# Fused attention and expert block on 8 cores: order of the last four heads, eight output units in head 15, output projection three tiles ahead

## Chip, cores and metric

The kernel runs on all 8 cores of one Trainium2 chip. Each core takes one of the 8 sequences and runs the same program; nothing is exchanged between cores. The metric is device time in microseconds (us) of the slowest core.

## What is computed

For each sequence of 2048 tokens of width 2048 (the reference, cut to what matters):

```python
x = x + attn(layernorm(x))      # 16 heads of 128, causal softmax, output weights W_O
x = x + ffn(layernorm(x))       # 8 experts of rank 64, the best one is taken per token

q, k, v = x @ W_Q[h].T, x @ W_K[h].T, x @ W_V[h].T
scores = where(causal, -1e9, q @ k.T / sqrt(128))
z = softmax(scores) @ v;  out = sum over h of z @ W_O[h].T

logits = x @ Wr.T + br;  probs = softmax(logits)
y = ((x @ A[e].T) @ B[e].T) / 64 of the expert e with the greatest logit, times its probability
```

## The kernel before

One hand-written program per engine; semaphores tie them together. Matmuls take bf16 and add up in float32. A tile is 128 tokens, so there are 16 tiles. Every engine runs its own list in order, and the lists are made from a few tables at the top of the file.

**Start.** The layer norm of x is transposed into `xnT` in SBUF, while V of head pair 0 and Q and K of head 0 are computed.

**Heads.** 256 steps, 16 for each of the 16 heads; step `seq` is head `seq // 16`, place k = `seq % 16`. The table `ORDER_A` (heads 0 to 13) or `ORDER_B` (heads 14 and 15, `LATE`) says which query tile a step takes. A tile t needs scores against (t+1)*128 keys: tiles 0 to 7 ("small") are one chunk of up to 1024 keys, tiles 8 to 15 ("big") two. The chunks rotate over three PSUM buffers `sc`, so the chunk n can be written only when the exponential of chunk n-3 is done (`scores`, L398). A step runs:

- TensorE: `scores`, then the units that `units_at` gives to this step, then a PV product if `PV_AT` names one.
- VectorE: `row_max(seq)` (the least of the negated scores), then `normalize(seq - 1)`: divide the rows by their sum, once ScalarE has written them.
- ScalarE: `exps(seq)`, then it takes the results of the units and of PV out of PSUM.
- SyncE: `p_turn(seq)`, a DMA transpose of the normalized rows into `pT`, `store_z`, and in heads 14 and 15 `late_loads`, one load per step.
- GpSimd: one weight load per step in heads 0 to 13, and the small operations of the second layer norm (`g_scale`).

**Units** are the work that fills TensorE beside the attention: a ("qk", head, idx) unit is one quarter of Q or K of the next head (16 matmuls of 512 columns, `qk_unit`), a ("v", pair, tile) unit is V of one tile for a pair of heads (16 matmuls of 256 columns, `v_unit`), and an ("o", i, dmc) unit is one quarter of the output projection of the i-th tile in the order `P3` (16 matmuls of 512 columns, `out_proj`). V of pair 7 is needed by heads 14 and 15, Q and K of head 15 by head 15. `PV_A`, `PV_B`, `PV_C` say how many steps after a head's start each pair of query tiles gets its PV product.

**Behind head 15.** For each i a round of the loop at the end of the TensorE block: three quarters of the output projection of tile i+2, `experts_in(i)` (router and first expert factor), the fourth quarter, `experts_turn(i)`, and `experts_out(i - 1)`. VectorE adds the projection to the residual tile `xt` (`o_evac`), collects the statistics (`g_stats`, `g_moments`), GpSimd works out mean and scale (`g_scale`), ScalarE applies them (`g_apply`), and SyncE transposes the result with a DMA into `gT` (`g_turn`), which `experts_in` reads. The residual tiles live in six buffers; GpSimd stores a finished tile and loads a later one into a free buffer.

Several late buffers lie on memory that earlier data still hold: `zin`, `faT`, `fbB` and the third and fourth `xt` on `xnT`, the fifth `xt` on the V weights, the first two on V, Q and K of head 14. So their loads wait for units to be done.

Of the kernel before, what the change touches and what calls it, by code (L numbers as in the profile page):

```python
# [29 lines left out]
ORDER_B = (7, 6, 8, 5, 9, 4, 10, 3, 11, 2, 12, 1, 13, 0, 14, 15)  # L30
PV_A = {7: 6, 0: 7, 6: 10, 1: 11, 5: 14, 2: 15, 4: 18, 3: 19}
PV_B = {3: 4, 4: 8, 2: 9, 5: 12, 1: 13, 6: 16, 0: 17, 7: 19}
PV_C = {3: 4, 4: 7, 2: 8, 5: 11, 1: 12, 6: 15, 0: 16, 7: 18}
# [3 lines left out]
          15: ((0, 0), (1, 0), (0, 1), (1, 1), (0, 2), (1, 2), (0, 3), (1, 3))}  # L37
QK_REST = ((0, 0), (0, 1), (0, 2), (0, 3), (1, 3), (1, 0), (1, 2), (1, 1))
V_SEQ = (10, 11, 0, 1, 2, 3, 4, 5, 6, 7, 8, 9, 12, 13, 14, 15)
# [3 lines left out]
Z_OUT = 120  # L43

# [27 lines left out]
def v_index(pair, tile):  # L72
    return V_SEQ.index(tile) if 1 <= pair <= 6 else tile


def v_need(pair, last):
    return 16 * pair + (16 if 1 <= pair <= 6 else last + 1)
# [45 lines left out]
def units_at(h, k):  # L123
    units = []
    if h == 15:
        if k in (0, 1, 5, 7):
            units.append(("qk", 15, {0: 4, 1: 5, 5: 6, 7: 7}[k]))
        elif k == 2:
            units.append(("v", 7, 15))
        elif k in (8, 10, 12, 14):  # L130
            units.append(("o", 0, k // 2 - 4))
    elif h == 14:
        tiles = {4: 8, 5: 9, 6: 10, 8: 11, 10: 12, 12: 13, 14: 14}
        if k < 4:
            units.append(("qk", 15, k))
        elif k in tiles:
            units.append(("v", 7, tiles[k]))
    else:
        if h == 13 and k % 2 == 0:
            units.append(("v", 7, k // 2))  # L140
# [30 lines left out]
def build_program():  # L171
# [16 lines left out]
    with es:  # L188
# [164 lines left out]
        def o_bank(i, dmc):  # L353
            if i == 0:
                return acc[bank_of[("o", 0, dmc)]][:, 0:512]
# [11 lines left out]
        def _(pe):  # L367
# [69 lines left out]
            def out_proj(i, dmc):  # L437
                n = 4 * i + dmc
                p = P3[i] // 2
                if i == 0:  # L440
                    b = claim(("o", 0, dmc))
                    freed[b] = (o_ev, n + 1)
                    if dmc == 0:
                        pe.wait_ge(wo_ld, 16 * 64)
                elif n < 6:
# [36 lines left out]
            def experts_out(i, chunks):  # L482
                pe.wait_ge(ht_ev, i + 1)
                if i == 0:
                    pe.wait_ge(fb_ld, 128)
                    pe.wait_ge(z_ev, 128)
                for dmc in chunks:
# [53 lines left out]
            for dmc in range(4):  # L541
                out_proj(NT - 1, dmc)
# [8 lines left out]
        def _(dve):  # L551
# [144 lines left out]
            for seq in range(256):  # L696
                late = seq in (249, 251, 253, 255)
                if late:
                    o_evac(0, (seq - 249) // 2)
# [3 lines left out]
                if late:  # L703
                    g_stats(0, (seq - 249) // 2)
            normalize(255)
            g_moments(0)
            for dmc in range(4):
                o_evac(1, dmc)
                g_stats(1, dmc)
            g_moments(1)  # L710
            for t in range(NT - 3):
                for dmc in range(3):
                    o_evac(t + 2, dmc)
                    g_stats(t + 2, dmc)
                route(t)
                h_evac(t)
                o_evac(t + 2, 3)
                g_stats(t + 2, 3)
                g_moments(t + 2)
# [4 lines left out]
            for dmc in range(4):  # L724
                o_evac(NT - 1, dmc)
                g_stats(NT - 1, dmc)
            g_moments(NT - 1)
# [12 lines left out]
        def _(act):  # L740
# [86 lines left out]
            for t in range(NT):  # L827
# [3 lines left out]
                if t == NT - 4:  # L831
# [3 lines left out]
        def _(pool):  # L835
# [113 lines left out]
            for h in range(14):  # L949
                for k in range(16):  # L950
# [194 lines left out]
```

## Time and profile before

| | us |
|---|---|
| median of 3 runs (lowest, highest) | 1337.75 (1336.03, 1338.8) |
| the profiled execution, its own time | 1343.59 |
| its span on the slowest core (core 7) | 1342.0 |
| spans of the other cores | 1330.1 to 1337.9 |

The span is the time from the first to the last instruction of one core; the profiled execution's own time is 1.6 us more. A profile row of the form "start, duration, engine, line, operation" comes from one engine; the square bracket behind it is the time in which that engine was idle just before, and what released it. The engines are PE (TensorE), PEld (its weight loads), DVE (VectorE), ACT (ScalarE), POOL (GpSimd) and SPq (SyncE's queue, on which DMAs are issued). PEclk is the granted TensorE clock as a share of 2.4 GHz.

### The profile page before, as it was taken

Reading aid. Unit: us, or ns where it says so; the run is one execution under the profiler, and the core shown is the slowest. Engines: PE = TensorE matmul, PEld = TensorE weight load, DVE = VectorE, ACT = ScalarE, POOL = GpSimd, SP = SyncE. Lnnn points to the kernel's source line nnn. Section 1 sums busy time; section 2 is a strip of 40 time slices with the busy share of each in tenths; the row PEclk is TensorE's granted clock in tenths of the full one; section 3 lists DMA queues with packets and bytes.
Section 4 is the critical chain, followed back from the end, with each engine's and each line's share of the span. In section 5 each row is a group of like instructions: output and inputs, shape, how many; then the busy total and the mean of one; then the engine's idle time right before and its main releaser. Section 6 shows DMA issues by size and latency. Waiting matters only on the chain.

```text
span 1342.0 us, 26094 instructions; the slowest of 8 cores (1330.1 to 1342.0 us)
## 1 busy us (share of the span) xinstructions
PE 1274.8 (95%) x7936; PEld 758.4 (57%) x7936; DVE 801.9 (60%) x2014; ACT 575.3 (43%) x1218; POOL 251.7 (19%) x522
## 2 busy tenths in 40 slices
PE   1899999999999999999999998998899999999998
PEld 1655666566666666666666654555545455555555
DVE  4734666666666666666666667565674454545545
ACT  2544555555555555555555555555542111101110
POOL 1221212121121111112112101100002223323222
PEclk9999999999999999999999999999999999999999
DMA  9996999999999999999999868965987768687764
GB/s 246 288 171 75 134 138 130 129 144 123 147 140 132 134 133 143 132 134 138 131 147 126 134 112 137 127 106 112 169 164 155 161 135 171 157 154 125 141 126 141
DMA packets 408486, 192.65 MB, mean 144 GB/s; under 512 B 342016, under 2 KB 391936, under 8 KB 406304
## 3 DMA queue, kind: packets, MB, share of 16 engines
q1 hardware_dynamic: 358400, 117.92, 53.2%
q0 software_dynamic: 49952, 73.07, 36.4%
q8 instruction: 69, 1.13, 0.4%
q14 instruction: 65, 0.53, 0.2%
HBM read 121.21 MB, written 28.87 MB: 112 GB/s over the span
## 4 chain that ended last, share of the span: by engine, by line
PE 80%; DMA 9%; DVE 4%; issue 3%; ACT 2%; SPq 1%; POOL 0%; DVEq 0%; ACTq 0%; POOLq 0%
PE acc L393 29%; PE acc L382 14%; PE sc L455 14%; PE acc L430 7%; PE sc L413 7%; DMA pT<-pbig 2%; PE sc L467 2%; PE acc L491 2%; PE sc L491 2%; DMA pT<-psmall 2%; PE sc L471 2%; DMA gT<-gb 2%; ACT pbig L780 2%; DMA xst<-x 2%; DMA wqk<-wk 1%
## 5 line engine op out<-in xcount | busy, mean ns | idle before, releaser
L393 PE MATMUL acc<-xnT,wqk 128*128 128x512 bf16 x2048 | 466.2, 381 | 3.6 <-DMA wqk<-wk 3.4
L393 PEld LDWEIGHTS acc<-xnT,wqk 128*128 128x128 bf16 x2048 | 199.5, 98 | 231.9 <-issue 9.7
L780 ACT ACTIVATE pbig<-sc,nmx 128x1024 bf16<-128x1024 f32 (+7 forms) x256 | 234.8, 924 | 67.0 <-DVE nmx L612 46.8
L382 PE MATMUL acc<-wvp,xnT 128*128 128x256 bf16 x2048 | 247.9, 275 | 3.5 <-DMA xnT<-xnb 3.2
L382 PEld LDWEIGHTS acc<-wvp,xnT 128*128 128x128 bf16 x2048 | 199.7, 99 | 56.9 <-issue 15.1
L599 DVE TENSOR_REDUCE negm<-sc 128x1 f32<-128x896 f32 (+5 forms) x196 | 134.8, 688 | 158.4 <-PE sc L413 158.0
L455 PE MATMUL sc<-woT,zin 128*128 128x512 bf16 x900 | 204.0, 379 | 0.0
L413 PE MATMUL sc<-kT,qT 128*128 128x512 bf16 (+3 forms) x640 | 161.3, 348 | 15.1 <-ACT pbig L780 13.2
L455 PEld LDWEIGHTS sc<-woT,zin 128*128 128x128 bf16 x900 | 87.9, 98 | 102.5
L752 ACT ACTIVATE vs<-acc 128x256 bf16<-128x256 f32 x128 | 49.0, 383 | 218.4 <-PE acc L382 218.2
L430 PE MATMUL acc<-pT,vs 128*128 128x256 bf16 x1024 | 133.5, 273 | 8.1 <-DMA pT<-pbig 4.7
L610 DVE TENSOR_REDUCE negm<-sc 128x1 f32<-128x1024 f32 x112 | 136.7, 1221 | 0.6
L430 PEld LDWEIGHTS acc<-pT,vs 128*128 128x128 bf16 x1024 | 98.7, 98 | 37.5 <-issue 16.5
L635 DVE TENSOR_TENSOR xt<-sc,xt 128x512 f32<-128x512 f32 x60 | 41.4, 690 | 129.0 <-PE sc L455 129.0
L780 ACT ACTIVATE psmall<-sc,nmx 128x256 bf16<-128x256 f32 (+7 forms) x128 | 94.9, 742 | 46.6 <-DVE nmx L603 34.4
L628 DVE TENSOR_SCALAR pbig<-pbig,rinv 128x1920 bf16<-128x1920 bf16 (+7 forms) x128 | 81.5, 636 | 14.3 <-DVE rinv L623 0.9
L413 PEld LDWEIGHTS sc<-kT,qT 128*128 128x128 bf16 x640 | 56.3, 98 | 53.3 <-issue 24.1
L788 ACT ACTIVATE gb<-xt,nmr,rstd 128x2048 bf16<-128x2048 f32 x16 | 33.5, 2093 | 123.2 <-POOL nmr L857 123.2
L864 POOL DMA_DIRECT2D wqk<-wq x60 | 31.7, 529 | 214.2 <-ACT pbig L780 125.5
L793 ACT ACTIVATE expl<-lg,lmn 128x8 f32<-128x8 f32 x16 | 4.8, 300 | 147.2 <-DVE lmn L656 147.2
L853 POOL TENSOR_TENSOR vare<-mv,epsv 128x1 f32<-128x1 f32 x16 | 3.0, 189 | 330.1 <-DVE mv L647 330.1
L864 POOL DMA_DIRECT2D wqk<-wk x56 | 30.0, 536 | 181.2 <-ACT pbig L780 156.0
(89 smaller groups left out, 1233.5 us busy)
## 6 DMA issues: line engine op xcount, KB each, us to landing
xst<-x SPq DMA_DIRECT2D x15, 1024.0 KB, 16.0
out<-xt POOLq DMA_DIRECT2D x60, 256.0 KB, 4.0
xt<-x POOLq DMA_DIRECT2D x52, 256.0 KB, 11.2
woT<-wo POOLq DMA_DIRECT2D x64, 128.0 KB, 6.2
wqk<-wq POOLq DMA_DIRECT2D x60, 128.0 KB, 4.7
zd<-zs SPq DMA_DIRECT2D x120, 64.0 KB, 4.2
wvp<-wv POOLq DMA_DIRECT2D x56, 128.0 KB, 4.9
wqk<-wk POOLq DMA_DIRECT2D x56, 128.0 KB, 5.2
```

What stands on the lines that cost most here:

```text
L382: mm = pe.matmul(acc[b][:, 0:256], xnT[:, j, dc, c:c+128], wvp[pair % 2][:, dc, :], start=(dc == 0), stop=(dc == DC-1))
L393: mm = pe.matmul(acc[b][:, 0:512], wqk[:, n % 3, dc, :], xnT[:, j, dc, :], start=(dc == 0), stop=(dc == DC-1))
L413: mm = pe.matmul(sc[n % 3][:, o:o+k1-k0], qT[h % 2][:, tile*128:(tile+1)*128], kT[h % 2][:, k0:k1], start=True, stop=(k1 < keys or h not i ...
L430: pe.matmul(acc[b][:, 0:256], vs[(h // 2) % 2][:, blk, e0:e0+128], blocks[:, blk, :], start=(blk == 0), stop=False)
L455: mm = pe.matmul(o_bank(i, dmc), z, woT[:, h, dmc*512:(dmc+1)*512], start=(h == 0), stop=(h == NH-1))
L491: mm = pe.matmul(y_bank[dmc], hmT[:, i % 2, q, :], fbB[:, q, dmc*512:(dmc+1)*512], start=(q == 0), stop=(q == 3))
L599: then_own(dve.tensor_reduce(negm[:, r, 0:1], sc[n % 3][:, 0:o], axis=AX.X, op=ALU.min))
L610: then_own(dve.tensor_reduce(negm[:, r, 2:3], sc[n % 3][:, 0:1024], axis=AX.X, op=ALU.min))
L628: dve.tensor_scalar(rows, rows, rinv[:, q:q+1], None, op0=ALU.mult).then_inc(s_nrm, 1)
L752: act.activation(vs[pair % 2][:, tile, :], acc[bank_of[("v", pair, tile)]][:, 0:256], AF.Copy).then_inc(v_ev, 1)
L780: act.activation(p_rows(seq)[:, beg:end], sc[n % 3][:, 0:end-beg], AF.Exp, bias=nmx[:, seq % 4:seq % 4 + 1], scale=-1.0, accum_out=sums[:, ...
L864: pool.dma_start(out=wqk[:, n % 3, 4*q:4*q+4].rearrange("p c e -> p (c e)"), in_=src[n // 2, :, 512*q:512*q+512]).then_inc(wqk_ld[n % 3], 16)
```

## The change

- `ORDER_B` is another order of the tiles in heads 14 and 15; some big tiles now follow each other. `PV_B` and `PV_C` move PV products one to three steps later.
- The V units of pair 7 (16 of them) stood at head 13 (8), head 14 (7), head 15 (1). The table `V7_AT` now puts five into head 12, three into head 13 and eight into head 14, in the order `V_SEQ`.
- The eight QK units of head 15 stood at steps 0 to 3 of head 14 and 0, 1, 5, 7 of head 15. `QK15_AT` puts five into head 14 (k = 0, 2, 7, 11, 13) and three into head 15 (k = 0, 2, 4).
- Head 15 takes eight output units instead of four (`O_AT`): both of the first tiles. Behind head 15 the projection runs three tiles ahead of the experts instead of two.
- The loads of heads 14 and 15 are put at other steps. The third residual tile is loaded at steps 5 to 8 of head 15 instead of after step 15; the fourth and fifth by GpSimd from step 12 of head 15, instead of after the first transpose of the second layer norm. In the loop GpSimd loads tile i+5 right after it stored tile i-1, into the same buffer.
- ScalarE applies the last layer norm one round later in its own list (`t == NT - 3`).

The tables show little of the order that results. At three places it stands here as the engines get it.

The first place is TensorE at the start of head 12, from its first scores on (L413 before, L414 after: scores; L382, L383: a V unit; L393, L394: a QK unit; L430 with L433, and L431 with L434: a PV product; `wvp_52` are the V weights). Before:

```order
L413 MATMUL sc<-kT_59,qT_57 128x512 x4
L413 MATMUL sc<-kT_59,qT_57 128x256
L393 MATMUL acc<-xnT,wqk 128x512 x16
L413 MATMUL sc<-kT_59,qT_57 128x512
L413 MATMUL sc<-kT_59,qT_57 128x384
L413 MATMUL sc<-kT_59,qT_57 128x512 x2
```

After:

```order
L414 MATMUL sc<-kT_59,qT_57 128x512 x4
L383 MATMUL acc<-wvp_52,xnT 128x256 x16
L414 MATMUL sc<-kT_59,qT_57 128x256
L394 MATMUL acc<-xnT,wqk 128x512 x16
L414 MATMUL sc<-kT_59,qT_57 128x512
L414 MATMUL sc<-kT_59,qT_57 128x384
L414 MATMUL sc<-kT_59,qT_57 128x512 x2
L383 MATMUL acc<-wvp_52,xnT 128x256 x16
```

A V unit now stands between the scores of steps 0 and 1, and another behind those of step 2.

The second place is TensorE in the middle of head 15 (L455 and L456 with `woT`: an output unit; L417 and L418: the causal mask added by a matmul). Before, steps 9 and 10:

```order
L413 MATMUL sc<-kT_60,qT_58 128x256
L417 MATMUL sc<-maskU,idb 128x128
L430 MATMUL acc<-pT_68,vs_62 128x256 x11
L433 MATMUL acc<-pT_68,vs_62 128x128
L413 MATMUL sc<-kT_60,qT_58 128x512 x3
L413 MATMUL sc<-kT_60,qT_58 128x256
L417 MATMUL sc<-maskU,idb 128x128
L455 MATMUL acc<-woT,zin 128x512 x15
L455 MATMUL acc<-woT,z_55 128x512
```

After, steps 11 and 12:

```order
L414 MATMUL sc<-kT_60,qT_58 128x512 x3
L414 MATMUL sc<-kT_60,qT_58 128x256
L418 MATMUL sc<-maskU,idb 128x128
L456 MATMUL acc<-woT,zin 128x512 x15
L456 MATMUL acc<-woT,z_55 128x512
L414 MATMUL sc<-kT_60,qT_58 128x256
L418 MATMUL sc<-maskU,idb 128x128
L456 MATMUL acc<-woT,zin 128x512 x15
L456 MATMUL acc<-woT,z_55 128x512
L431 MATMUL acc<-pT_68,vs_62 128x256 x11
L434 MATMUL acc<-pT_68,vs_62 128x128
```

Where a small step had only its scores, it now has an output unit too.

The third place is the end of ScalarE's list (L788, L789: `g_apply`; L793, L794: the router's exponential). Before:

```order
L788 ACTIVATE gb_63<-xt1_70,nmr_87,rstd_86 128x2048
L793 ACTIVATE expl_95,sume_96<-lg_93,lmn_94 128x8
L788 ACTIVATE gb_63<-xt2_71,nmr_87,rstd_86 128x2048
L788 ACTIVATE gb_63<-xt3_72,nmr_87,rstd_86 128x2048
L793 ACTIVATE expl_95,sume_96<-lg_93,lmn_94 128x8 x3
```

After:

```order
L789 ACTIVATE gb_63<-xt1_70,nmr_87,rstd_86 128x2048
L794 ACTIVATE expl_95,sume_96<-lg_93,lmn_94 128x8
L789 ACTIVATE gb_63<-xt2_71,nmr_87,rstd_86 128x2048
L794 ACTIVATE expl_95,sume_96<-lg_93,lmn_94 128x8
L789 ACTIVATE gb_63<-xt3_72,nmr_87,rstd_86 128x2048
L794 ACTIVATE expl_95,sume_96<-lg_93,lmn_94 128x8 x2
```

The last normalization now stands behind the exponential of the fourteenth tile's router.

The diff, cut to its core:

```diff
-ORDER_B = (7, 6, 8, 5, 9, 4, 10, 3, 11, 2, 12, 1, 13, 0, 14, 15)
+ORDER_B = (7, 6, 9, 8, 5, 11, 4, 10, 12, 2, 3, 13, 1, 14, 0, 15)
-PV_B = {3: 4, 4: 8, 2: 9, 5: 12, 1: 13, 6: 16, 0: 17, 7: 19}
-PV_C = {3: 4, 4: 7, 2: 8, 5: 11, 1: 12, 6: 15, 0: 16, 7: 18}
+PV_B = {3: 5, 4: 9, 2: 10, 5: 12, 1: 13, 6: 17, 0: 18, 7: 19}
+PV_C = {3: 4, 4: 7, 2: 10, 5: 12, 6: 14, 1: 15, 0: 17, 7: 18}
+O_AT = (6, 7, 8, 10, 11, 12, 14, 15)
+V7_AT = (192, 194, 196, 204, 206, 210, 212, 218, 225, 227, 228, 229, 230, 232, 233, 239)
+QK15_AT = (224, 226, 231, 235, 237, 240, 242, 244)
...
@@ tensor, behind head 15
-            out_proj(1, 0)
-            out_proj(1, 1)
+            out_proj(2, 0)
             pv(126)
-            out_proj(1, 2)
+            out_proj(2, 1)
             pv(127)
-            out_proj(1, 3)
+            out_proj(2, 2)
+            out_proj(2, 3)
             for i in range(NT - 3):
-                out_proj(i + 2, 0)
-                out_proj(i + 2, 1)
-                out_proj(i + 2, 2)
+                out_proj(i + 3, 0)
+                out_proj(i + 3, 1)
+                out_proj(i + 3, 2)
                 experts_in(i)
-                out_proj(i + 2, 3)
+                out_proj(i + 3, 3)
                 experts_turn(i)
                 if i:
                     experts_out(i - 1, range(4))
-            for dmc in range(4):
-                out_proj(NT - 1, dmc)
...
@@ scalar
-                if t == NT - 4:
+                if t == NT - 3:
                     g_apply(NT - 1)
...
@@ gpsimd
+            pool.wait_ge(qk_mm, qk_count(15, 7))
+            pool.wait_ge(v_mm, 128)
+            at_step(15, 12)
+            for q in range(4):
+                xt_load(3, q)
             g_scale(0)
+            for q in range(4):
+                xt_load(4, q)
             g_scale(1)
+            for q in range(4):
+                load_z(2, q)
             pool.wait_ge(g_T[0], 16)
             for q in range(4):
-                xt_load(3, q)
-            for q in range(4):
-                load_z(2, q)
-            for q in range(4):
-                xt_load(4, q)
+                xt_load(5, q)
...
-                if i % 2 and i // 2 + 3 < 8:
+                if i % 2 == 0 and i // 2 + 3 < 8:
...
                     for q in range(4):
                         store(i - 1, q)
-                    if i + 4 < NT:
+                    if i + 5 < NT:
                         for q in range(4):
-                            xt_load(i + 4, q)
+                            xt_load(i + 5, q)
...
@@ sync, late_loads: n = 16 * (h - 14) + k
-                if 5 <= n < 9:
-                    load_fa(n - 5)
-                elif 9 <= n < 13:
-                    load_z(0, n - 9)
+                if 6 <= n < 10:
+                    xt_load(0, n - 6)
+                elif 10 <= n < 13:
+                    load_fa(n - 10)
                 elif 13 <= n < 17:
-                    xt_load(0, n - 13)
+                    load_z(0, n - 13)
                 elif 17 <= n < 21:
                     xt_load(1, n - 17)
                 elif 21 <= n < 25:
-                    load_z(1, n - 21)
+                    xt_load(2, n - 21)
                 elif 25 <= n < 29:
-                    load_fa(n - 21)
-                elif n == 31:
-                    for q in range(4):
-                        xt_load(2, q)
+                    load_z(1, n - 25)
+                elif n >= 29:
+                    load_fa(n - 26)
```

## Rows read from the trace of the kernel before

**Rows 1.** The page: busy time by engine.

```profile
PE 1274.8 (95%) x7936; PEld 758.4 (57%) x7936; DVE 801.9 (60%) x2014; ACT 575.3 (43%) x1218; POOL 251.7 (19%) x522
```

**Rows 2.** Timeline of TensorE, heads 12 and 13: idle times in square brackets.

```profile
797.10 0.54 PE L413 MATMUL sc<-kT,qT 128*128 128x512 bf16 x2 [0.61 <-ACT pbig L780]
798.20 0.59 PE L413 MATMUL sc<-kT,qT 128*128 128x512 bf16 x2 [0.56 <-ACT pbig L780]
...
822.75 0.59 PE L413 MATMUL sc<-kT,qT 128*128 128x512 bf16 x2 [0.75 <-ACT pbig L780]
835.86 1.57 PE L430 MATMUL acc<-pT,vs 128*128 128x256 bf16 x11 [1.96 <-DMA pT<-pbig]
856.96 0.92 PE L430 MATMUL acc<-pT,vs 128*128 128x256 bf16 x7 [0.21 <-issue]
```

**Rows 3.** Timeline of TensorE, heads 14 and 15: first, last and longest idle times.

```profile
927.38 0.94 PE L413 MATMUL sc<-kT,qT 128*128 128x512 bf16 x3 [1.45 <-ACT pbig L780]
...
937.92 0.59 PE L413 MATMUL sc<-kT,qT 128*128 128x512 bf16 x2 [2.34 <-ACT pbig L780]
...
969.64 1.35 PE L430 MATMUL acc<-pT,vs 128*128 128x256 bf16 x7 [2.35 <-DMA pT<-psmall]
...
1005.38 0.59 PE L413 MATMUL sc<-kT,qT 128*128 128x512 bf16 x2 [1.18 <-ACT pbig L780]
```

**Rows 4.** Timeline of the loop: a wait for `gT`, the stores of two successive rounds.

```profile
1052.81 1.96 PE L467 MATMUL sc<-faT,gT 128*128 128x264 bf16 x16 [1.61 <-DMA gT<-gb]
...
1253.33 2.22 POOL L913 DMA_DIRECT2D out<-xt  x4 [0.45 <-DVE xt L688]
...
1274.41 2.21 POOL L913 DMA_DIRECT2D out<-xt  x4 [0.45 <-DVE xt L688]
```

**Rows 5.** Timeline of the end: ScalarE's last normalization and two waits of TensorE.

```profile
1312.59 2.10 ACT L788 ACTIVATE gb<-xt,nmr,rstd 128x2048 bf16<-128x2048 f32 x1 [15.40 <-POOL nmr L857]
...
1316.57 0.38 PE L478 MATMUL sc<-idb,hm 128*128 128x128 bf16 x4 [1.57 <-DVE hm L673]
...
1318.23 3.57 PE L467 MATMUL sc<-faT,gT 128*128 128x264 bf16 x16 [0.41 <-DVE hmT L682]
```

**Rows 6.** Busy time in a stretch: PE, PEld, DVE, ACT, POOL, then clock, DMA share, GB/s.

```profile
960.00:980.00 20.00, 16.42 (x96) 9.40 (x95) 10.73 (x24) 8.55 (x21) 0.00 (x0) 0.91 1.10 193
```

**Rows 7.** Timeline of TensorE: a V unit, one at half clock, and a QK unit.

```profile
928.21 1.91 PE L382 MATMUL acc<-wvp,xnT 128*128 128x256 bf16 x16
929.96 1.15 PE L430 MATMUL acc<-pT,vs 128*128 128x256 bf16 x9
...
939.07 3.42 PE L382 MATMUL acc<-wvp,xnT 128*128 128x256 bf16 x16
...
951.64 3.62 PE L393 MATMUL acc<-xnT,wqk 128*128 128x512 bf16 x16
955.09 1.58 PE L430 MATMUL acc<-pT,vs 128*128 128x256 bf16 x13
```

**Rows 8.** Timeline of VectorE: row minima of two big tiles, one output eviction.

```profile
936.26 0.16 DVE L592 TENSOR_TENSOR nmx<-negm 128x1 f32<-128x1 f32 x1
...
941.94 0.16 DVE L592 TENSOR_TENSOR nmx<-negm 128x1 f32<-128x1 f32 x1
...
985.97 0.69 DVE L635 TENSOR_TENSOR xt<-acc,xt 128x512 f32<-128x512 f32 x1 [1.29 <-PE acc L455]
```

**Rows 9.** Transposes into `pT`, heads 14 and 15: first and last issue, then issue to landing.

```profile
L1008 SPq DMA_TRANSPOSE pT<-pbig x17: 1228/1572/3366, 899.1 to 1011.8; - x17
...
DMA to landing us min/median/max: 2.3/4.0/6.8
```

**Rows 10.** Issue to landing in the loop, core 7: stores, `xt` loads, transposes into `gT`.

```profile
DMA to landing us min/median/max: 2.4/5.9/12.9
DMA to landing us min/median/max: 6.1/11.2/14.2
DMA to landing us min/median/max: 5.7/14.3/15.5
```

More of the change, by code:

```diff
@@ L36 @@
           14: ((0, 0), (0, 1), (0, 2), (0, 3), (1, 1), (1, 2), (1, 0), (1, 3)),
-          15: ((0, 0), (1, 0), (0, 1), (1, 1), (0, 2), (1, 2), (0, 3), (1, 3))}
+          15: ((0, 0), (0, 1), (1, 1), (1, 0), (0, 2), (1, 2), (0, 3), (1, 3))}
 QK_REST = ((0, 0), (0, 1), (0, 2), (0, 3), (1, 3), (1, 0), (1, 2), (1, 1))
+O_AT = (6, 7, 8, 10, 11, 12, 14, 15)
+V7_AT = (192, 194, 196, 204, 206, 210, 212, 218, 225, 227, 228, 229, 230, 232, 233, 239)
+QK15_AT = (224, 226, 231, 235, 237, 240, 242, 244)
 V_SEQ = (10, 11, 0, 1, 2, 3, 4, 5, 6, 7, 8, 9, 12, 13, 14, 15)
@@ L43 @@
 Z_OUT = 120
+Z_FREE = 3
 def order_of(h):
@@ L72, in v_index @@
 def v_index(pair, tile):
-    return V_SEQ.index(tile) if 1 <= pair <= 6 else tile
+    return V_SEQ.index(tile) if pair else tile
 def v_need(pair, last):
-    return 16 * pair + (16 if 1 <= pair <= 6 else last + 1)
+    return 16 * pair + 1 + max(v_index(pair, tile) for tile in range(last + 1))
 def chunks_of(tile):
@@ L125, in units_at @@
     if h == 15:
[L126 to L131, printed above, removed]
-    elif h == 14:
[L133 to L137, printed above, removed]
-    else:
-        if h == 13 and k % 2 == 0:
-            units.append(("v", 7, k // 2))
+        if 240 + k in QK15_AT:
+            units.append(("qk", 15, QK15_AT.index(240 + k)))
+        elif k in O_AT:
+            units.append(("o", O_AT.index(k) // 4, O_AT.index(k) % 4))
+    elif h == 14:
+        if 224 + k in V7_AT:
+            units.append(("v", 7, V_SEQ[V7_AT.index(224 + k)]))
+        elif 224 + k in QK15_AT:
+            units.append(("qk", 15, QK15_AT.index(224 + k)))
+    else:
+        if 16 * h + k in V7_AT:
+            units.append(("v", 7, V_SEQ[V7_AT.index(16 * h + k)]))
         elif h < 12 and k % 2 == 0:
@@ L353, in o_bank @@
         def o_bank(i, dmc):
-            if i == 0:
-                return acc[bank_of[("o", 0, dmc)]][:, 0:512]
+            if i < 2:
+                return acc[bank_of[("o", i, dmc)]][:, 0:512]
             return sc[0][:, (dmc % 2) * 512:(dmc % 2) * 512 + 512]
@@ L439, in out_proj @@
                 p = P3[i] // 2
-                if i == 0:
-                    b = claim(("o", 0, dmc))
+                if i < 2:
+                    b = claim(("o", i, dmc))
                     freed[b] = (o_ev, n + 1)
-                    if dmc == 0:
+                    if n == 0:
                         pe.wait_ge(wo_ld, 16 * 64)
-                elif n < 6:
+                elif n < 10:
                     pe.wait_ge(s_exp, CHUNKS * NH - 2)
@@ L486, in experts_out @@
                     pe.wait_ge(z_ev, 128)
+                    pe.wait_ge(o_ev, 8)
                 for dmc in chunks:
@@ L696, in _ @@
             for seq in range(256):
-                late = seq in (249, 251, 253, 255)
+                late = seq - 241 in O_AT
+                n = O_AT.index(seq - 241) if late else 0
                 if late:
-                    o_evac(0, (seq - 249) // 2)
+                    o_evac(n // 4, n % 4)
                 row_max(seq)
@@ L703, in _ @@
                 if late:
-                    g_stats(0, (seq - 249) // 2)
+                    g_stats(n // 4, n % 4)
+                    if n == 3:
+                        g_moments(0)
+            o_evac(1, 3)
             normalize(255)
-            g_moments(0)
+            g_stats(1, 3)
+            g_moments(1)
             for dmc in range(4):
-                o_evac(1, dmc)
-                g_stats(1, dmc)
-            g_moments(1)
+                o_evac(2, dmc)
+                g_stats(2, dmc)
+            g_moments(2)
             for t in range(NT - 3):
                 for dmc in range(3):
-                    o_evac(t + 2, dmc)
-                    g_stats(t + 2, dmc)
+                    o_evac(t + 3, dmc)
+                    g_stats(t + 3, dmc)
                 route(t)
                 h_evac(t)
-                o_evac(t + 2, 3)
-                g_stats(t + 2, 3)
-                g_moments(t + 2)
+                o_evac(t + 3, 3)
+                g_stats(t + 3, 3)
+                g_moments(t + 3)
                 ht_evac(t)
@@ L723, in _ @@
                         y_evac(t - 1, dmc)
[L724 to L727, printed above, removed]
             for t in range(NT - 3, NT):
@@ L1024, in load_z @@
                     stored_z(p)
+                    sp.wait_ge(qk_mm, qk_count(15, Z_FREE))
                 h0, h1 = 4 * q, min(15, 4 * q + 4)
@@ L1030, in load_fa @@
                     sp.wait_ge(f_cast, 16 * 32)
-                    sp.wait_ge(qk_mm, qk_count(15, 3))
+                    sp.wait_ge(qk_mm, qk_count(15, 2))
                 sp.dma_start(out=faT[:, 2*q:2*q+2, :].rearrange("p c e -> p (c e)"),
@@ L1036, in load_fb @@
                 if q == 0:
-                    sp.wait_ge(qk_mm, qk_count(15, 5))
-                    sp.wait_ge(v_mm, 124)
+                    sp.wait_ge(qk_mm, qk_count(15, 7))
+                    sp.wait_ge(v_mm, 128)
                 sp.dma_start(out=fbB[:, q // 2, (q % 2)*1024:(q % 2)*1024+1024],
@@ L1096, in _ @@
                     late_loads(seq // 16, seq % 16)
+            load_fa(6)
+            load_fa(7)
             for t in range(NT):
```

## Prediction, made before the changed kernel ran

> **What bounds the kernel now.** I read the page first. TensorE is busy 95% of the span [rows 1]; the other engines matter only where they make it wait. The page belongs to core 7, the slowest; the next core's span ends 4.1 us below its 1342.0. Then I read TensorE's timeline for its idle times. The change does not reach what lies before head 12. What it can reach sits in three places.
>
> - Heads 12 and 13: ten idle times, 5.8 us in all. The reader is to see the first two, 0.61 and 0.56 us, where scores wait for an exponential to free a buffer, 0.75 us of the same kind later, 1.96 us for a transpose, and a last one of 0.21 us in head 13 [rows 2].
> - Heads 14 and 15: fourteen idle times from 927.4 to 1005.4, 14.1 us in all; the two longest are 2.34 us (scores wait for ScalarE) and 2.35 us (PV waits for a transpose) [rows 3].
> - The end: 1.61 us for the second `gT` [rows 4], then 1.57 and 0.41 us in the last round, because ScalarE was in the last normalization (1312.6 to 1314.7) when the router's exponential was wanted [rows 5].
>
> A fourth place is the clock. In 960 to 980 its mean is 0.91 [rows 6]. Right behind the idle times of 2.34 and 2.35 us TensorE runs at 1.2 instead of 2.4 GHz: the V unit at 939.07 takes 3.42 us where one takes 1.91 [rows 3, 7]. Core 7 has four such stretches after head 11 (behind the waits of 1.96, 2.34, 2.35 and 1.57 us), and each costs about what that V unit loses, 1.5 to 1.7 us.
>
> **Why TensorE waits in head 14.** A V unit takes 1.75 us of it and a QK unit 3.45 (from one start to the next) [rows 7]; an output unit has 16 matmuls of the same 512 columns, so 3.45 too. With three score buffers, the scores of a big tile wait for the exponential of the big tile before, and that for its row minimum. Two successive minima of big tiles stand 5.7 us apart [rows 8]: that is the chain's own pace late in the head. TensorE's work between two big tiles there is about 0.9 us of scores, 0.2 of the small tile's, 1.75 of the V unit and 1.1 of PV, some 4.1 us. The difference of 1.6 us is what the rows show as idle.
>
> **The change, part by part.** No matmul is added or removed; TensorE's busy time at full clock stays. Only idle time and clock can move.
>
> *Heads 12 and 13.* A V unit now stands between the scores of steps 0 and 1 of head 12, and more at its steps 2, 4, 12 and 14. 1.75 us of work covers the first 1.17 us, the small ones behind it and most of the 1.96 us. The 0.75 us stays, since step 8 has no V unit. Head 13 loses the V units of steps 0 and 8, so by the pattern of head 12 it gets 1.17 and 0.75 us. 5.8 becomes 0.75 + 1.17 + 0.75 = 2.7: a gain of 3.1 us.
>
> *Heads 14 and 15.* I laid the new order out by hand with these durations. In head 14 the work between big tiles is now, behind tile 10, 4.1 us; behind tile 12, 6.4 (two V units, two PVs); behind 13, 5.7; behind 14, 4.8. Against a pace of 5.7 to 6.6 us, with some start in hand from the first seven steps, I find waits of 0.2 us, and of 0.75 and 0.7 us at tile 15. In head 15 every interval but those of two steps has at least one unit of 3.45 us; four waits of 0.1 to 0.2 us are left. That is 2.3 us instead of 14.1. Each of the four added output units brings VectorE an eviction of 0.69 us [rows 8] and statistics over the same 128x512 values, for which I take as much: 5.5 us. VectorE is busy for 10.7 of the 20 us in head 15's row [rows 6]: covered, and if not, it would lengthen the chain of minima. One new wait is at the last PV, which needs the transpose of tile 15. Before, 5.8 us passed from the end of its scores (1005.4 + 0.6) [rows 3] to the issue of that transpose at 1011.8 [rows 9]; one eviction, one statistics and one more eviction now stand between (2.0), and it lands in 4.0 us: 11.8 us. TensorE has 10.9 us of work there (three output units, two PVs). 0.9 us. Further, the third, fourth and fifth `xt` (1 MB each) now load in head 15 beside the transposes: three PV products (one in step 14, the last two) have 3.4 to 6.5 us between normalization and use, and transposes landed in 2.3 to 6.8 us [rows 9]. From zero to 3 x 3.4 us; I take 2.0, as most stay near the median. Together 14.1 - 2.3 - 0.9 - 2.0 = 8.9 us gained.
>
> *Queues.* SyncE's list has the same DMAs but for the third `xt`, which moves from four behind step 15 to one a step at 5 to 8; its waits (all QK and V units done) are met at step 4. Each issue is short beside a step of 3 us or more. On GpSimd the fourth and fifth `xt` move from behind the first `gT` landing to step 12: nothing is queued behind them that is needed before head 15 ends.
>
> *Three tiles ahead.* `g_apply(t+2)` no longer waits for this round's statistics, so `gT` is ordered earlier in a round. At the start, five output units (17.25 us) stand between the last PV and the first `experts_in`, four before. The 1.61 us go. In the last round the exponential is no longer behind the normalization: 1.57 and 0.41 us go. The transposition of the last tile then starts later against its use; it has 8.9 us where it needs 5.7 with little traffic [rows 10]. Gain 3.6 us.
>
> *Clock.* Three of the four stretches at half clock go with their waits, one stays for the waits in head 13 and at the end of head 14: 3 x 1.6 = 4.8. The ends are 0 and 6.6. The Trainium skill (TensorE: Matmul & The Clock Gate, on the warm-up) says that where such stretches fall varies from run to run; by it none could be credited to the change for sure, and the sum would lose these 4.8 us (a rival below). I keep them, as each of the four here stands behind one of the long waits.
>
> *Sum.* 1343.6 - 3.1 - 8.9 - 3.6 - 4.8 = 1323.2, against the profiled execution. That execution is 5.8 us over the median of the runs, so it held something that they did not, and the half-clock stretches and the `gT` wait may be part of it. From the median, without the clock's term, the sum is 1337.75 - 15.6 = 1322.2. Between the two, and with a little for waits that I don't see, I take **1323.0**.
>
> **Rivals.**
>
> *The idle time only moves.* Two big tiles in a row fill the three buffers, and eight more VectorE operations stand in the chain. If half of the 14.1 us stayed instead of 5.2, it would be 1.9 us more, with one more half-clock stretch each in heads 14 and 15 3.2 more, and a pace of head 13 like head 12's over all of its steps 1 more: 1329. For it: before, the chain alone set the pace for 8 steps. Against it: between long waits TensorE gets up to 3.45 us more work per step.
>
> *The clock gives nothing back.* If as many half-clock stretches come as before, behind shorter waits, the 4.8 us are not gained: 1328. For it: waits of 0.7 and 1.2 us stay in heads 13 and 14. Against it: waits of 0.5 to 1.45 us have no such stretch behind them on core 7.
>
> *Transposes late in head 15.* GpSimd's two loads run while SyncE's transposes do. In the loop, where both meet, transposes land in 14.3 us [rows 10] instead of 4.0 [rows 9]. If the last three PVs saw this, they would wait some 10 us less the room of 3.4 to 6.5 each, partly at once: 8 us, so 1331. It decides from landings above 7 us. The Trainium skill (DMA: Bandwidth & Descriptors, on the descriptor generators) says that each DMA engine serves the queues of both kinds in turn; by it the transposes would get about half an engine and land in some 8 us (an estimate), and the sum would be 1327 instead. The trace agrees as far as transposes with loads beside them are the slow ones.
>
> *Slower: the ring of residual buffers.* This one ends above the time before. GpSimd now loads tile i+5 into the buffer that it has just stored, so it waits for the store to land, in each of ten rounds. The stores are issued as a round ends, and take 2.2 us to issue; the next ones come 21.1 us later [rows 4]. The loaded tile is used one round and one output unit after that end, at 21.1 + 3.5 = 24.6 us. Less 1.8 for the last store's issue and 2.2 for the four loads', 20.6 us are left for both landings, and 2.6 more before TensorE itself waits. The medians are 5.9 + 11.2 = 17.1, the longest 12.9 + 14.2 = 27.1 [rows 10]. If each round ran over by 2 us, it would be 20 us: 1343. For it: those longest values. Against: they come with a transpose, stores and loads issued at one time, and the transpose is now issued well before the stores. It decides from 23.2 us for the two landings.
>
> **How the numbers follow.** The forecast case (1317 to 1327) gets 0.66, the moved idle time 0.12, the clock alone 0.06, late transposes 0.06, the ring 0.06, and 0.04 a case in which nearly all idle time and all half-clock stretches go (1316 or less). The time is that of the first. The range runs from 1316 to 1333: it takes in the first four cases with the bounds above and leaves out the ring and the extreme. 0.2% is 2.7 us, about what a measurement of this kernel can tell from no change. All cases but the ring are faster, except a tail of the late transposes: faster 0.92, within 0.2% 0.03, slower 0.05.
>
> **What would show it.** In the changed profile TensorE's idle time from head 12 to the end of head 15 should be near 8 us instead of 20, with single waits below 2 us; the wait for `gT` in the second round gone; no wait for `hm` in the last full round, and the last normalization behind the exponential; one or two half-clock stretches after head 11 instead of four; no wait for `xt` loads on VectorE that TensorE feels. Waits of over 2 us for `pT` in the last steps of head 15, or idle time in every round of the loop, would make me wrong.

## The result and the profile after

| | before | changed |
|---|---|---|
| median of 7 runs, us | 1338.8 | 1330.9 |
| lowest and highest, us | 1336.0 to 1341.6 | 1321.0 to 1333.8 |
| the profiled execution's span, slowest core, us | 1342.0 | 1329.3 |

The ratio is 0.9919, 95% interval 0.9898 to 0.9940: 0.8% faster, clear of the 0.2% that a measurement of this kernel can tell. (The quotient of the two medians alone is 0.9941.) A second measurement on another chip gave 0.9927 (0.9904 to 0.9951). The changed kernel's runs spread over 12.8 us, those of before over 5.6. Executions in which the cores of one die ran at a clearly lower clock than the others are left out of every ratio.

The spans of the cores say more than the median. First the list of spans and clocks of the changed kernel:

```profile
core 0: 1321.4 us, clock 0.992
core 1: 1313.7 us, clock 0.997
core 2: 1329.3 us, clock 0.991
core 3: 1328.5 us, clock 0.995
core 4: 1314.0 us, clock 0.998
...
core 7: 1318.1 us, clock 0.995
```

Cores 1 and 4 end at 1314, cores 2 and 3 at 1329, on the same program. The metric takes the slowest. So the question is what those two do. Here are TensorE's waits from 980 us to the end, first of core 2, then of core 1 (waiting instruction, what released it, then us in total, number of waits, the longest):

```profile
PE acc L431 <- DMA pT<-pbig: 9.9, 1, 9.9
PE sc L456 <- DMA zin<-zd: 3.4, 1, 3.4
PE acc L456 <- DVE xt L635: 0.6, 1, 0.6
```

```profile
PE acc L431 <- DMA pT<-pbig: 3.3, 2, 1.7
```

The two long waits of core 2 stand just behind head 15. Core 2's timeline of TensorE shows the first output unit behind head 15, the last PV product, and the unit behind it:

```profile
1000.46 3.40 PE L456 MATMUL sc<-woT,zin 128*128 128x512 bf16 x15 [3.40 <-DMA zin<-zd]
...
1017.87 3.36 PE L431 MATMUL acc<-pT,vs 128*128 128x256 bf16 x15 [9.91 <-DMA pT<-pbig]
...
1021.13 4.30 PE L456 MATMUL sc<-woT,zin 128*128 128x512 bf16 x15
```

The last PV product waits 9.9 us for the transpose of tile 15. Its 15 matmuls take 3.36 us where core 1's take 1.80: TensorE is at 1.2 instead of 2.4 GHz. The stretch at half clock begins at 1012.7, inside the wait, and ends at 1022.9, so of its 10.2 us some 5.1 lie behind the wait and cost about 2.5 (an estimate: half of them). Two windows of core 2 show it, with the clock in the third column from the end:

```profile
1010.00:1020.00 10.00, 2.13 (x11) 1.55 (x12) 0.00 (x0) 0.00 (x0) 0.00 (x0) 0.64 0.83 159
1020.00:1030.00 10.00, 10.00 (x44) 4.72 (x43) 2.08 (x3) 4.35 (x3) 1.35 (x3) 0.85 0.46 87
```

The queues of core 2 before the wait, SyncE's and GpSimd's:

```profile
992.44 7.42 SPq L1014 DMA_TRANSPOSE pT<-pbig  x1
...
1002.52 4.83 SPq L1014 DMA_TRANSPOSE pT<-pbig  x1
```

```profile
985.37 2.14 POOL L908 DMA_DIRECT2D xt<-x  x4 [104.12 <-ACT psmall L781]
...
989.09 2.23 POOL L908 DMA_DIRECT2D xt<-x  x4 [0.22 <-issue]
...
1002.18 2.20 POOL L897 DMA_DIRECT2D zin<-zd  x4 [0.46 <-issue]
```

GpSimd issues the two residual tiles (`xt`) at 985.4 and 989.1, and its four loads of the third z block just as tile 15's transpose is issued. The transpose before that (7.42 us) holds SyncE's queue, and so the next ones are issued late. The transposes of the last steps land so (least, median, longest), core 2:

```profile
DMA to landing us min/median/max: 3.3/7.0/15.2
```

Before, 4.0 in the median and 6.8 at the longest [rows 9]. The wait of 3.4 us for `zin` is the second z block: its loads were issued from 978.5 to 990.5 and took up to 9.7 us.

The rest of the profile went as meant. TensorE's waits of core 2 from 785 to 985 us, where core 7 had some 20 us of idle time before in heads 12 to 15 [rows 2, 3]:

```profile
PE sc L414 <- ACT pbig L781: 3.0, 5, 1.2
PE acc L431 <- DMA pT<-pbig: 1.6, 2, 1.3
```

Over the eight cores, heads 12 and 13 have 3.0 to 4.1 us of idle time and heads 14 and 15 1.6 to 4.1. In the loop and in the last round TensorE has no wait; the 1.57 and 0.41 us [rows 5] and the 1.61 us [rows 4] are gone. And the loop's transfers have become short. Issue to landing on core 2, stores, `xt` loads, transposes into `gT`:

```profile
DMA to landing us min/median/max: 2.4/3.0/4.7
DMA to landing us min/median/max: 3.3/4.1/5.2
DMA to landing us min/median/max: 3.6/3.7/6.8
```

Medians of 3.0, 4.1 and 3.7 us stand in place of 5.9, 11.2 and 14.3 [rows 10]. One round of GpSimd's timeline shows what is different:

```profile
1257.11 2.22 POOL L914 DMA_DIRECT2D out<-xt  x4 [12.15 <-DVE xt L688]
1263.00 2.17 POOL L908 DMA_DIRECT2D xt<-x  x4 [3.67 <-DMA out<-xt]
```

The loads start only when the store has landed, and the round's transpose into `gT` is issued at 1251.3, well ahead of both. They no longer meet. Before, the round's store, transpose and loads went out at 1253.3, 1255.2 and 1255.6. No experiment took this apart from the rest of the change.

### The profile page after: what moved, and what is told of

Its sections match the earlier page's. It is cut to its first block, busy times and chain, and to the rows that moved or that the text cites. A ratio compares the mean times of both kernels' runs of the same rounds, so it can differ in the third digit from the quotient of the medians.

```text
span 1329.3 us, 26100 instructions; the slowest of 8 cores (1313.7 to 1329.3 us)
## 1 busy us (share of the span) xinstructions
PE 1269.8 (96%) x7936; PEld 758.4 (57%) x7936; DVE 801.9 (60%) x2014; ACT 574.1 (43%) x1218; POOL 252.2 (19%) x522
## 4 chain that ended last, share of the span: by engine, by line
PE 85%; DMA 6%; DVE 3%; ACT 2%; SPq 2%; issue 2%; DVEq 0%; POOL 0%; ACTq 0%; POOLq 0%
PE acc L394 29%; PE acc L383 15%; PE sc L456 14%; PE acc L431 8%; PE sc L414 8%; DMA pT<-pbig 3%; PE sc L468 2%; PE sc L472 2%; PE acc L493 2%; PE sc L493 2%; DMA xst<-x 2%; PE acc L456 2%; ACT pbig L781 1%; SPq L1014 1%; DMA wqk<-wk 1%
## 5 line engine op out<-in xcount | busy, mean ns | idle before, releaser
L394 PE MATMUL acc<-xnT,wqk 128*128 128x512 bf16 x2048 | 464.4, 380 | 3.0 <-DMA wqk<-wk 3.0
L394 PEld LDWEIGHTS acc<-xnT,wqk 128*128 128x128 bf16 x2048 | 199.2, 98 | 229.3 <-issue 5.9
L383 PE MATMUL acc<-wvp,xnT 128*128 128x256 bf16 x2048 | 247.0, 275 | 3.6 <-DMA xnT<-xnb 3.2
L383 PEld LDWEIGHTS acc<-wvp,xnT 128*128 128x128 bf16 x2048 | 199.2, 98 | 56.7 <-issue 15.1
L456 PE MATMUL sc<-woT,zin 128*128 128x512 bf16 x840 | 191.3, 380 | 3.4 <-DMA zin<-zd 3.4
L414 PE MATMUL sc<-kT,qT 128*128 128x512 bf16 (+3 forms) x640 | 159.3, 347 | 4.2 <-ACT pbig L781 3.1
L431 PE MATMUL acc<-pT,vs 128*128 128x256 bf16 x1024 | 134.2, 275 | 13.9 <-DMA pT<-pbig 12.2
L456 PEld LDWEIGHTS sc<-woT,zin 128*128 128x128 bf16 x840 | 82.3, 98 | 99.7 <-issue 4.7
L431 PEld LDWEIGHTS acc<-pT,vs 128*128 128x128 bf16 x1024 | 99.2, 98 | 44.6 <-issue 23.2
L635 DVE TENSOR_TENSOR xt<-sc,xt 128x512 f32<-128x512 f32 x56 | 38.7, 692 | 137.6 <-PE sc L456 137.6
L794 ACT ACTIVATE expl<-lg,lmn 128x8 f32<-128x8 f32 x16 | 4.8, 300 | 255.6 <-DVE lmn L656 255.6
L628 DVE TENSOR_SCALAR pbig<-pbig,rinv 128x1280 bf16<-128x1280 bf16 (+7 forms) x128 | 81.5, 636 | 14.3 <-DVE rinv L623 0.9
L414 PEld LDWEIGHTS sc<-kT,qT 128*128 128x128 bf16 x640 | 56.7, 98 | 39.6 <-issue 8.4
L908 POOL DMA_DIRECT2D xt<-x x52 | 28.0, 546 | 167.2 <-ACT psmall L781 104.1
L621 DVE TENSOR_TENSOR ssum<-sums 128x1 f32<-128x1 f32 x128 | 20.2, 158 | 63.7 <-ACT pbig L781 63.2
```

The costliest lines, as they stand in the source:

```text
L383: mm = pe.matmul(acc[b][:, 0:256], xnT[:, j, dc, c:c+128], wvp[pair % 2][:, dc, :], start=(dc == 0), stop=(dc == DC-1))
L394: mm = pe.matmul(acc[b][:, 0:512], wqk[:, n % 3, dc, :], xnT[:, j, dc, :], start=(dc == 0), stop=(dc == DC-1))
L414: mm = pe.matmul(sc[n % 3][:, o:o+k1-k0], qT[h % 2][:, tile*128:(tile+1)*128], kT[h % 2][:, k0:k1], start=True, stop=(k1 < keys or h not i ...
L431: pe.matmul(acc[b][:, 0:256], vs[(h // 2) % 2][:, blk, e0:e0+128], blocks[:, blk, :], start=(blk == 0), stop=False)
L456: mm = pe.matmul(o_bank(i, dmc), z, woT[:, h, dmc*512:(dmc+1)*512], start=(h == 0), stop=(h == NH-1))
L628: dve.tensor_scalar(rows, rows, rinv[:, q:q+1], None, op0=ALU.mult).then_inc(s_nrm, 1)
```

## Experiments

Theory X: the two residual tiles (2 MB) that GpSimd loads from step 12 on crowd the transposes. Theory Z: the third z block does, which GpSimd issues just ahead of tile 15's transpose. Theory S: SyncE's own loads in between do it alone. Ratios are against the kernel before on the same chip, with 95% intervals.

### Which load makes the last transpose late

`a1_xt34_late`: the fourth and fifth residual tile behind the last PV product.

```diff
             at_step(15, 12)
-            for q in range(4):
-                xt_load(3, q)
             g_scale(0)
-            for q in range(4):
-                xt_load(4, q)
             g_scale(1)
             for q in range(4):
                 load_z(2, q)
+            pool.wait_ge(pv_mm, 128)
+            for q in range(4):
+                xt_load(3, q)
+            for q in range(4):
+                xt_load(4, q)
             pool.wait_ge(g_T[0], 16)
```

> The changed kernel, with the fourth and fifth residual tile (2 MB, GpSimd) loaded only after the last PV product, all else as in the change. Theory X (these two loads beside the transposes make tile 15's transpose land 15 us after its issue on some cores): the longest wait of TensorE for pT at the last PV falls from 9.9 us to under 3 us on all cores, the slowest core's span falls to about 1317, time about 1319 us. Theory Z (the z load that GpSimd issues just ahead of that transpose does it): the wait stays at 8 us or more on some cores, time 1328 to 1333 us. Theory S (SyncE's own loads in between do it): as Z.

Ratio 0.9886 (0.9863 to 0.9909), 1323.3 us. The wait for `pT` at the last PV is at most 1.6 us on all cores. But the slowest core has a new one:

```profile
PE sc L468 <- DMA gT<-gb: 5.4, 1, 5.4
PE acc L431 <- DMA pT<-pbig: 0.8, 1, 0.8
```

The loads now meet the first transpose into `gT`, which the first router waits for: 0.9 to 5.4 us on six cores. So X holds for the wait itself, the size of the gain does not (1323 instead of 1319). The transpose of tile 14, which held SyncE's queue for 4.6 to 7.4 us in the changed kernel, holds it for 1.5 or 1.6 us here. Core 2:

```profile
993.67 1.52 SPq L1015 DMA_TRANSPOSE pT<-pbig  x1
```

`a2_z2_late`: only the third z block behind the last PV product.

```diff
             g_scale(1)
+            pool.wait_ge(pv_mm, 128)
             for q in range(4):
                 load_z(2, q)
```

> The changed kernel, with only GpSimd's load of the third z block moved behind the last PV product. Theory X: no change, a wait of 8 us or more on some cores, time 1328 to 1333 us. Theory Z: the wait falls under 3 us and the time to about 1319 us.

Ratio 0.9858 (0.9835 to 0.9881), 1320.0 us; once more, in `r_z2_late`, 0.9865 (0.9843 to 0.9888), 1322.6 us on a chip where the kernel before took 1341.3. Core 2's waits from 980 us to the end of the loop, in the first of the two:

```profile
PE acc L431 <- DMA pT<-pbig: 1.7, 1, 1.7
PE sc L456 <- DMA zin<-zd: 1.4, 1, 1.4
```

No core waits more than 1.7 us at the last PV. Theory Z's forecast (1319 us) came about, and its interval does not touch that of the change. Since either shift ends the long wait, X and Z are both too narrow: it takes the two residual tiles and the z block together. The transposes say what each does. The residual tiles alone still slow the transposes beside them: tile 14's lands in 6.1 to 10.5 us and holds the queue for 4.2 to 8.5 (3.5 or 3.6 us to land in `a1_xt34_late`). Core 2:

```profile
993.26 5.51 SPq L1015 DMA_TRANSPOSE pT<-pbig  x1
```

But tile 15's, without the z block beside it, lands in 5.8 to 6.6 us on every core, where it took 6.2 to 15.2. S falls as a cause by itself, as SyncE's loads were left as they were.

> The changed kernel with the third z block loaded behind the last PV product, once more, on the same chip as the changed kernel: ratio 0.986. If the first result came from the chip, it is 0.992.

`a3_all_late`: both shifts (`xt_load(3)`, `load_z(2)`, `xt_load(4)` behind `pool.wait_ge(pv_mm, 128)`).

> The changed kernel, with both loads of GpSimd (fourth and fifth residual tile and the third z block) behind the last PV product. Theories X and Z both: last PV waits under 2 us on all cores, time about 1318 us; the fourth residual tile lands some 11 us after its issue, which may cost TensorE up to 2 us at its first output unit. Theory S: waits of 8 us stay on some cores, time 1328 to 1333 us.

Ratio 0.9890 (0.9865 to 0.9914), 1325.4 us, 7 us more than the 1318 expected under X and Z. The last PV waits up to 1.8 us, as said. Waits of the first core:

```profile
PE sc L468 <- DMA gT<-gb: 8.9, 1, 8.9
```

Three blocks of loads go out from 1007.8 to 1014.2, and the first transpose into `gT` is issued at 1009.4. Its wait replaces the other one, with half-clock stretches of up to 10.2 us, which begin inside the wait. The expectation had priced the landing of the residual tile and not the transpose beside it.

### The order of SyncE's loads, and the place of the last PV

`a4_z1_first`: the changed kernel with `load_z(1, ...)` at steps 5 to 8 of head 15 and `xt_load(2, ...)` at 9 to 12.

> The changed kernel, with SyncE's loads of the second z block and of the third residual tile changed over in their order (z at steps 5 to 8 of head 15, the tile at 9 to 12). The wait of 2.3 to 3.4 us of TensorE for zin at the first output unit behind head 15 should go on all cores, for 2 to 3 us; the late transpose of tile 15 has less room then, as TensorE comes to the last PV earlier: theory X says that its wait grows by as much, so the time stays within 2 us of 1331 us. If zin was the cause of both, the time is about 1320 us.

Ratio 0.9921 (0.9893 to 0.9948), as the change. No core waits for `zin` any more, and the slowest one waits for `pT` instead:

```profile
PE acc L431 <- DMA pT<-pbig: 8.1, 2, 7.9
PE acc L431 <- DMA pT<-psmall: 3.8, 1, 3.8
```

The `zin` wait had only given the transposes time.

`a6_z2_late_z1_first` has both repairs.

> The changed kernel with both repairs: GpSimd's load of the third z block behind the last PV product, and SyncE's second z block ahead of the third residual tile. If the late z load is the cause of the long wait at the last PV, and the z order that of the wait before it, the two add up: no wait for zin behind head 15 (0.4 to 4.4 us with the first repair alone), waits for pT of 1 to 3 us, the slowest core's span about 1315.5, time about 1317.5 us, 2 to 3 us under the first repair alone (1320.0). If the wait for zin only gave the transposes time, the pT waits grow by as much and the time stays at 1320 us.

Ratio 0.9871 (0.9850 to 0.9892): not below `a2_z2_late`. The two don't add up. `zin` is never waited for, while the slowest core now waits 3.5 us for the transpose of tile 0, at the PV before the last.

`a7_and_pv_later` moves the last PV one output unit back as well.

```diff
             out_proj(2, 1)
-            pv(127)
             out_proj(2, 2)
+            pv(127)
             out_proj(2, 3)
```

> As the kernel with both repairs, and the last PV product stands one output unit (3.45 us) later. If the transposes of tiles 0 and 15 land 4 to 8 us after their issue, the last wait for pT (1 to 3 us) goes and 1 to 2 us are gained over it: about 1316 us. The second last PV keeps its own wait. A gT wait at the first router may take the place of it, since ScalarE's first normalization is queued behind the last PV's result and has one output unit less: then 0 us.

Ratio 0.9849 (0.9835 to 0.9863). The last PV waits nowhere; the one before it up to 3.4 us, as feared. A second measurement did not bear the size out:

> The kernel with both repairs and the later last PV, once more. If its waits add up as its profile showed (all cores at 1311.9 to 1319.8 us), it is 1 to 2 us under the kernel with the late z load alone, ratio 0.985; if the order of SyncE's loads does nothing for the slowest core, the two are the same within 0.2%.

It gave 0.9880 (0.9852 to 0.9908), with executions from 1323 to 1339 us, beside 0.9865 for the late z load alone. The two versions can't be told apart. The version to keep is the simplest, `a2_z2_late`: it beats both the kernel before and the change.

> The changed kernel once more, unchanged, beside the next two on one chip: ratio 0.992 as at first.

That run is the second measurement of the change given above: 0.9927, on the chip of `r_z2_late`, and again the intervals of the two do not touch.

### The parts in heads 12 to 15

`c1_v7_head13`, upon `a2_z2_late`:

```diff
-V7_AT = (192, 194, 196, 204, 206, 210, 212, 218, 225, 227, 228, 229, 230, 232, 233, 239)
+V7_AT = (208, 210, 212, 214, 216, 218, 220, 222, 225, 227, 228, 229, 230, 232, 233, 239)
```

> The changed kernel with the late z load, and the eight V units of pair 7 that stood in heads 12 and 13 back in head 13, one at each even step. By the prediction's term for heads 12 and 13, idle time there goes from 3.0 to 3.7 us back to about 5.5, and nothing else moves: time 1320.0 + 2.5 = 1322.5 us. Rival: heads 14 and 15 feel the different lead of TensorE, and the waits there change by more than 1 us.

Idle time in heads 12 and 13 is 4.4 to 6.2 us, on the median core 5.2 instead of 3.4, so 1.8 more. The waits of core 5 from 785 to 900 us:

```profile
PE sc L414 <- ACT pbig L781: 3.3, 6, 0.8
PE acc L431 <- DMA pT<-pbig: 2.3, 1, 2.3
```

Half-clock stretches come back on three cores in head 12: on core 5 behind the 2.3 us, on the other two at waits of 1.1 us that follow two of 0.6 and 0.7 closely. The ratio is 0.9902 (0.9888 to 0.9916), 0.004 or some 6 us over `a2_z2_late`, more than idle time and clock explain (1.8 and 1.7 us). The two ratios come from two chips. The two slowest cores also wait 3.2 and 4.0 us for `zin`; whether the table's shift caused that or the chip did was not separated.

`c2_order_old`, upon `a2_z2_late`: `ORDER_B`, `PV_B` and `PV_C` as before.

> The changed kernel with the late z load, and the tile order and PV places of before (ORDER_B, PV_B, PV_C), while units and loads stay where the change put them. Theory F (the fill matters: units at the right steps cover the chain of minima): idle time in heads 14 and 15 rises from 2.4 us to at most 6, time about 1323 us. Theory O (the order matters, since it spaces the big tiles): it rises to 8 us or more, with half-clock stretches in head 14, time 1327 us or more.

Up to the last scores, idle time in heads 14 and 15 is 5.0 to 5.2 us on every core, as theory F said, not 8 or more. So the fill at the right steps does most of it there: of 12 to 15 us before, all but 5 go without the new order. Most of what is left stands in one place, core 7:

```profile
945.53 1.01 PE L414 MATMUL sc<-kT,qT 128*128 128x512 bf16 x2 [3.66 <-ACT pbig L781]
```

With these 3.66 us come half-clock stretches in head 14 on seven of eight cores. And one more product belongs to head 15: the PV of tiles 12 and 13, behind the last scores. The old places put it at step 15, with tile 13 at step 12; the change has it one step earlier, at 14, and tile 13 at 11. It waits 2.4 to 7.8 us for a transpose. Core 0, the product (13 blocks here and one more, so tiles 12 and 13) and the waits from 900 us to the end of the loop:

```profile
1007.41 2.93 PE L431 MATMUL acc<-pT,vs 128*128 128x256 bf16 x13 [7.80 <-DMA pT<-pbig]
```

```profile
PE acc L431 <- DMA pT<-pbig: 7.8, 1, 7.8
PE sc L414 <- ACT pbig L781: 5.2, 3, 3.7
```

With it the two heads have 7.4 to 13.0 us of idle time, and the time is theory O's as well: ratio 0.9915 (0.9901 to 0.9929). So theory F is right for the scores and wrong for the heads as a whole. Theory O is right on the stretches and the time, but a good part of its idle time is not the spacing of the big tiles. It is once more a late transpose: tile 13's lands in 10.7 to 16.1 us, with GpSimd's loads issued from step 12 on. Before the change, without those loads, TensorE waited less than 0.2 us at this place. That the loads are the cause here was not tested by itself.

### The last normalization

`b1_apply_swap`: the kernel before with one line of the change.

```diff
-                if t == NT - 4:
+                if t == NT - 3:
                     g_apply(NT - 1)
```

> The kernel before, with one line of the change: ScalarE's last normalization one round later in its list, behind the router's exponential. By the prediction's term for the last round, the waits of 1.57 us (for hm) and 0.41 us (for hmT) go on every core, and the last tile's transpose still lands before its use (it starts some 3 us later and had 12.4 us from its issue to its use): 2.0 us gained, ratio 0.9985. Rival: the last experts_in waits for the transpose by as much as the others gave: ratio 1.0.

The end of the slowest core; the matmuls of `experts_turn` in the last full round (L478) and of the next `experts_in` (L467) had waited 1.57 and 0.41 us [rows 5]:

```profile
1313.76 0.30 ACT L793 ACTIVATE expl<-lg,lmn 128x8 f32<-128x8 f32 x1 [14.11 <-DVE lmn L656]
...
1315.06 2.10 ACT L788 ACTIVATE gb<-xt,nmr,rstd 128x2048 bf16<-128x2048 f32 x1 [0.90 <-POOL nmr L857]
...
1317.30 0.39 PE L478 MATMUL sc<-idb,hm 128*128 128x128 bf16 x4
...
1318.54 1.96 PE L467 MATMUL sc<-faT,gT 128*128 128x264 bf16 x16
```

The exponential goes first, the normalization behind it, and TensorE waits for neither, on all eight cores. The ratio, 0.9990 (0.9970 to 1.0010), holds both the expected 0.9985 and 1.0: the profile shows the mechanism, the timing is too coarse for its 2 us.

## Why the prediction was right, and where it was not

The range (1316 to 1333) and the side were right. The 1323.0 us were 7.9 too few, and the measured time is not in the forecast case (1317 to 1327). It is where the rival "transposes late in head 15" had put it, 1331 us, with a chance of 0.06. So the range held because it had been drawn to take in that rival; the sum itself went wrong at the last PVs.

- **Heads 12 and 13.** Forecast 2.7 us of idle time left, found 3.0 to 4.1; the waits stand where the pattern of head 12 put them. Undoing this part alone brought 1.8 us of idle time back, against the 3.1 of the sum.
- **Heads 14 and 15.** Forecast 2.3 us within the heads and up to 2.0 for PVs; found 1.6 to 4.1 for both. Right in size, less so in place: the scores wait 0.4 us in one place, and the largest of the rest on most cores is one PV early in head 15, which waits 0.7 to 2.4 us for its transpose. The run with the old order adds that the units do most of this up to the last scores. VectorE's added work was not quite covered: on five cores an output unit waits 0.6 us for an eviction.
- **The last PVs.** This is the step that failed: "0.9 us" at the last PV, and of the late landings "I take 2.0, as most stay near the median". The last PV waited 1.7 to 10.1 us. The median of before was no guide, since it was taken without GpSimd's loads beside the transposes; the row that was nearer is that of the loop, 14.3 us, which the text kept for the rival. Tile 15's transpose took 6.2 to 15.2 us to land. "Each issue is short beside a step" failed too: tile 14's transpose held SyncE's queue for up to 7.4 us, and on core 2 tile 15's was issued 10.3 us behind the last matmul of its scores, where it is 7.2 on every core of `a1_xt34_late`. The sum also left out a moved step: it counted the three residual tiles and not the third z block, which moves from behind the first `gT` to just ahead of tile 15's transpose. `a2_z2_late` shows that this one move is worth 0.6%: without it the time is 1320 to 1323, at or somewhat under the forecast.
- **The wait for `zin`.** Not forecast: the second z block is loaded four steps later than before, against an output tile that comes sooner. It took 0.5 to 3.4 us on six cores, but `a4_z1_first` shows that it hid behind the transposes.
- **Three tiles ahead, and the end.** All 3.6 us of core 7's waits went; for 2.0 of them `b1_apply_swap` shows it apart.
- **Clock.** Forecast one half-clock stretch after head 11. Apart from the one in which every core ends, cores 1 and 4 have none. Cores 0, 2, 3 and 6 have one at the wait of the last PV, of 3.4 to 10.2 us; core 7 has one of 3.4 us behind its wait for `zin`, core 5 one at each. The stretches did go with their waits, and new ones came with the new waits; those of 6.8 and 10.2 us stand at waits of 4.3 us or more. But a wait does not settle it: at the two waits of head 13 (1.2 and 0.6 us) no core has a stretch in this profile, while in the second profile, `r_after`, cores 0 and 2 have one, at 851.2 and 849.2. This agrees with the Trainium skill (TensorE: Matmul & The Clock Gate, on the warm-up), which says of a kernel's start that the number of slow matmuls changes from run to run.
- **Rivals.** The late transposes came, for the kind of reason given, loads of GpSimd beside transposes of SyncE. But the rival counted two residual tiles and spread 8 us over three PVs; it took the z block as well, and nearly all of it fell on the last PV. The rule of the Trainium skill (DMA: Bandwidth & Descriptors, on the descriptor generators), that each DMA engine serves both kinds of queue in turn, gave 8 us for a landing (an estimate of the prediction). Tile 15's took 6.2 to 11.0 us on six cores, near it, and 15.2 on the two worst, nearly twice as much. The ring of residual buffers fell: its two landings take 7.1 us in the median of the 20.6 that there was room for, as the change also takes the transfers apart in time. The idle time did not merely move within the heads.

What stays open: why the same queue contents cost 1.7 us on one core and 10 on another. It was not tested whether the cores disturb each other in memory. Nor was it taken apart how much of tile 15's delay is the held queue and how much the slower landing.

## What to carry to other kernels

When loads are brought forward to relieve a later stage, list every transfer that ends up beside the ones TensorE still waits for, and price those at the landing time of the busiest stretch of the trace, not at their present median. Here a burst slowed the transposes issued beside and behind it; the harm to the time came where TensorE had no work left to cover it. So hold a burst back until the last urgent transfer has landed, but not so far that it meets the next one. On eight cores the slowest counts, so a wait that only two cores have sets the time, down to the span of the next slowest core (1323.0 behind 1328.5 us here); read the spans of all cores before the page of one.

## What the runs showed of the hardware

- A DMA transpose keeps SyncE's queue while it is issued. Tile 14's, 128x1920 in bf16, kept it 1.5 or 1.6 us in `a1_xt34_late`, but 4.6 to 7.4 us in the changed kernel, with 2 MB of GpSimd's loads issued just before; the transposes behind it start late as well.
- Stores, loads and transposes slow each other when they are issued together: apart in time their medians are 3.0, 4.1 and 3.7 us (core 2 of the changed kernel), together 5.9, 11.2 and 14.3 (core 7 before), for the same bytes in a round of 21 us.
- A stretch at half clock can begin inside a wait: at the wait of 9.9 us it lasted 10.2 us, of which 5.1 lay behind the wait. Behind the waits of 2.3 and 2.4 us in head 14 and for `zin` it lasted 3.4 us.
